# Second attention: the next tokens' sums one step sooner, and GpSimd's normalisation placed behind the next keys

**Trace summary.** How to read it: one execution, slowest core, us unless ns; L and a number is a source line. 1 busy time by engine, 2 the same in 40 slices (tenths; PEclk the granted TensorE clock), 3 DMA queues, 4 the chain that set the end, 5 groups by cost and what they waited for, 6 DMA issues and landing times.

```text
span 300.3 us, 5454 instructions
## 1 busy us (share of the span) xinstructions
PE 274.9 (92%) x1646; PEld 206.9 (69%) x1646; DVE 235.3 (78%) x661; ACT 132.1 (44%) x275; POOL 85.7 (29%) x161
## 2 busy tenths in 40 slices
PE   6699899989989979959899899899999999999993
PEld 5488666657657656549788788788866676676661
DVE  4887889958988989788878888787578779776572
ACT  1398452251242242387556576565432332422320
POOL 7467020100281122352744843942100100100000
PEclk9999999999999999999999999999999999999999
DMA  6910058284063063000000000000242240530640
GB/s 193 354 73 1 4 155 239 59 235 127 20 194 104 20 191 101 1 0 2 2 1 2 0 2 3 0 2 1 70 144 70 102 148 35 172 108 19 233 140 35
DMA packets 15066, 25.26 MB, mean 84 GB/s; under 512 B 2341, under 2 KB 4339, under 8 KB 14835
## 3 DMA queue, kind: packets, MB, share of 16 engines
q1 hardware_dynamic: 12968, 23.88, 25.3%
q10 hardware_dynamic: 2072, 1.07, 1.3%
HBM read 22.98 MB, written 1.25 MB: 81 GB/s over the span
## 4 chain that ended last, share of the span: by engine, by line
PE 71%; DMA 9%; DVE 8%; POOL 4%; issue 4%; ACT 2%; SPq 1%; POOLq 0%; DVEq 0%
PE S L543 25%; PE Ybank L565 16%; PE Ybank L714 10%; DMA CR<-comb_rows 4%; PE S L690 3%; PE bank L700 3%; DMA comb_rows<-ct 2%; DMA X<-in_x 2%; PE Tb L483 2%; PE Ybank L700 2%; POOL KT L355 1%; PE Tb L677 1%; PE bank L581 1%; PE Tb L589 1%; PE Tb L728 1%
## 5 line engine op out<-in xcount | busy, mean ns | idle before, releaser
L862 ACT ACTIVATE sg<-S 128x512 f32<-128x512 f32 x64 | 38.1, 596 | 71.0 <-PE S L543 64.0
L1206 DVE TENSOR_TENSOR hb<-sg,CR 128x512 f32<-128x512 f32 x64 | 45.2, 706 | 13.5 <-issue 5.0
L1199 DVE TENSOR_TENSOR sg<-sg,S 128x512 f32<-128x512 f32 x64 | 43.5, 680 | 3.5 <-PE S L543 2.1
L338 POOL TENSOR_TENSOR rstd<-ve,mhalf 128x4 f32<-128x4 f32 x11 | 11.1, 1012 | 108.0 <-DVE ve L1053 108.0
L714 PE MATMUL Ybank<-VX,pt 128*128 128x128 f32 (+1 forms) x320 | 40.9, 275 | 0.0
L714 PEld LDWEIGHTS Ybank<-VX,pt 128*128 128x128 f32 (+1 forms) x320 | 38.4, 192 | 0.4
L543 PE MATMUL S<-xh,WBH 128*128 128x512 f32 x64 | 33.2, 518 | 3.3 <-DVE sg L1199 3.0
L543 PE MATMUL S<-xh,UPH 128*128 128x512 f32 x64 | 36.1, 565 | 0.0
L565 PE MATMUL Ybank<-hb,downw 128*128 128x512 f32 x64 | 32.9, 598 | 0.4 <-DVE hb L1206 0.4
L565 PE MATMUL Ybank<-hb,W2T 128*128 128x512 f32 x64 | 32.9, 598 | 0.1
L1337 DVE TENSOR_REDUCE cmx<-S 128x8 f32<-128x616 f32 x32 | 25.4, 794 | 4.7 <-PE S L690 4.4
(11 more groups left out here) (164 smaller groups left out, 503.7 us busy)
## 6 DMA issues: line engine op xcount, KB each, us to landing
CR<-comb_rows SPq DMA_DIRECT2D x64, 128.0 KB, 3.1
CR<-comb_rows SPq DMA_DIRECT2D x32, 256.0 KB, 3.4
w13raw<-in_w SPq DMA_DIRECT2D x1, 1088.0 KB, 11.2
X<-in_x SPq DMA_DIRECT2D x4, 256.0 KB, 7.0
upraw<-in_up SPq DMA_DIRECT2D x4, 256.0 KB, 4.7
out_x<-X SPq DMA_DIRECT2D x4, 256.0 KB, 3.4
cT<-in_ctxT SPq DMA_DIRECT2D x2, 308.0 KB, 6.0
CN<-in_ctx SPq DMA_DIRECT2D x1, 616.0 KB
```

Source lines behind the costliest of these rows:

```text
L862: A(sg[:, k % 2, :], Gb[k % 2][:], ACT.Silu).then_inc(m.s_done, 1)
L1199: V.tensor_tensor(sg[:, k % 2, :], sg[:, k % 2, :], Ub[k % 2][:], ALU.mult).then_inc(m.t2, 1)
L1206: V.tensor_tensor(hb[:, k % 2, :], sg[:, k % 2, :], CR[:, k % RING, :], ALU.mult).then_inc(m.h_done, 1)
```

**Timings so far.**

| what | before |
|---|---|
| median of 3 runs (lowest, highest) | 301.14 us (301.1, 302.26) |
| profiled execution: time, span | 302.13 us, 300.3 us |
| TensorE busy | 274.9 us (92%) |
| VectorE busy | 235.3 us (78%) |
| ScalarE busy | 132.1 us (44%) |
| GpSimd busy | 85.7 us (29%) |

**Computes.**

```python
x = x + tanh(g_xattn[0]) * _L0_xattn_ref(_layernorm(x), ctx_1024, W, b)
x = x + tanh(g_ffn[0])   * _L0_ffn_ref(_layernorm(x), ...)          # 16 experts, top 4, one shared
x = x + tanh(g_xattn[1]) * _L1_xattn_ref(_layernorm(x), ctx_1024, Wq, bq, Wk, bk, Wv, bv, Wo, bo)
x = x + tanh(g_ffn[1])   * _L1_ffn_ref(_layernorm(x), ...)          # 8 experts, top 2

def _layernorm(x):                      # over the last axis, 128 wide
    m, v = mean(x), var(x)
    return (x - m) / sqrt(v + 1e-5)

def _L1_xattn_ref(query, ctx, ...):     # the second attention: 16 heads of 8
    q, k, v = query @ Wq.T + bq, ctx @ Wk.T + bk, ctx @ Wv.T + bv
    attn = softmax(einsum('bhqd,bhkd->bhqk', q * 8 ** -0.5, k))
    return einsum('bhqk,bhkd->bhqd', attn, v) @ Wo.T + bo
```

**Patch.** On GpSimd, the bias is added in step t = 1 behind the keys instead of in t = 0; centring and scaling are called in step t = 3, behind that step's keys and ahead of its values, instead of in t = 2. On VectorE, the sums (`bn_stats`) that `norm_stats` takes in t = 2 of the groups 1 and 2 are taken at the end of t = 3 of the group before. In group 0 all of `norm_stats` stays in t = 2. The work done is the same.

```diff
--- before.py
+++ after.py
@@ -424,13 +424,14 @@
                 for t in range(GB):
                     if not (last and t >= GB - 2):
                         expand_keys(GB * g + t + 2, t % 2)
+                    if t == 1:
+                        add_bo(g)
+                    if t == GB - 1 and not last:
+                        norm_apply(2 * NG + 3 + g, (g + 2) % NG)
                     if not (last and t == GB - 1):
                         place_values(GB * g + t + 1, (t + 1) % 2)
-                    if t == 0:
-                        add_bo(g)
                     if t == 2 and not last:
                         inv_std(2 * NG + 3 + g)
-                        norm_apply(2 * NG + 3 + g, (g + 2) % NG)
 
             inv_std(NG + 3)
             inv_std(NG + 4)
@@ -1041,10 +1042,14 @@
             def xt(g, t):
                 return X[:, bass.ds(g * GT + t * P, P)]
 
-            def norm_stats(n, g):
+            def norm_sums(n, g):
                 for t in range(GB):
                     i = V.bn_stats(st[:, t, :], xt(g, t))
                 i.then_inc(stats, 1)
+
+            def norm_stats(n, g, summed=False):
+                if not summed:
+                    norm_sums(n, g)
                 wait_apart(dve, stats, n)
                 for t in range(GB):
                     i = V.bn_aggr(mv[:, t, :], st[:, t, :])
@@ -1394,7 +1399,9 @@
                     if t == 1 and last:
                         route_add(mD, 0)
                     if t == 2 and not last:
-                        norm_stats(2 * NG + 3 + g, (g + 2) % NG)
+                        norm_stats(2 * NG + 3 + g, (g + 2) % NG, summed=g > 0)
+                    if t == GB - 1 and g + 1 < NG - 1:
+                        norm_sums(2 * NG + 4 + g, (g + 3) % NG)
 
             def c_ahead(k):
```

**Outcome.** The kernel now needs 1.1% less time.

The changed kernel took 298.13 us (median; 297.57 to 299.69, 6 runs) beside 301.19 us of the kernel before (301.05 to 303.7, 6 runs). The ratio is 0.9892, with a 95% interval of 0.9864 to 0.9919: 3.2 us less, between 2.4 and 4.1 us. The profiled execution took 299.69 us with a span of 297.9 us. The ratios of the experiments stand beside further runs of the kernel before: a median of 301.82 us in 23 runs (300.87 to 303.97 us), with a 24th of 1471.05 us left out.

What follows compares the result with a forecast made beforehand. TensorE sets the pace in the second attention, and each engine's order decides where it idles. Gains of 1.8 + 1.1 less 0.6 us give 2.3 us, so 301.1 becomes 298.8 us, range 298.0 to 300.5 us.

Steps and rivals of the forecast that it cites:

- The keys: Second attention, t = 3 of three groups: starting GpSimd's key spreading before centring and scaling removes 0.6 us each, 1.8 us.
- The sums: Second attention, groups 1 and 2: taking VectorE's sums earlier removes TensorE's 0.47 us wait for On, 1.1 us in all.
- The cost of the moved sums: End of t = 3, groups 0 and 1: VectorE's idle time shrinks, 0.3 us lost at each, 0.6 us in all.
- The ways to the other side: Sums delay maxima and update twice, scaling delays TensorE three times: 5.3 us against 2.9, near 303.5 us; slower 0.06.
- the later scaling: GpSimd, three groups: centring and scaling end 1.2 us later, still ahead of their transposition.
- The bias: GpSimd's bias, moved later, falls into that engine's idle time; no cost was counted.

**Why the prediction found the two waits and missed a cost.**

**The main cause.** In the last step (t = 3) of each of the first three groups of the second attention, TensorE stood idle for keys that GpSimd had queued behind another group's centring and scaling, and for an output (On) that VectorE normalised behind another group's sums. Both waits were an order of work and not an amount: VectorE was busy for 235.3 us before and 235.0 us after, GpSimd for 85.7 and 85.6 us. With both gone the step t = 3 fell from 5.93 to 4.57 us in groups 1 and 2, and to 5.27 us in group 0, where the sums stayed: 3.3 us between the same two blocks of scores (65.00 to 61.67 us), against 3.2 us by the ratio of the times (0.9892, of 301.14 us).

**The keys: right, a little small.** The prediction gave their wait the 0.6 us of idle time that the timeline prints beside the scores, in brackets, three times: 1.8 us. With centring and scaling moved alone the three steps lost 0.66 us each and the stretch 1.96 us, and the kernel took 299.46 us. The bracket is 0.59 us. The other 0.07 us is an overlap that a wait takes away: the scores, when nothing holds them, start 0.07 us before the end that the profile gives the matmuls ahead (169.10 + 1.28 - 170.31 in the changed kernel).

**The sums: the wait was right, its size was not.** The prediction gave their move 1.1 us in two groups. On top of the moved keys it gave 1.37 us (63.04 to 61.67 us), 0.69 us for each bracket of 0.47 us. Here the overlap that comes back is 0.17 us (166.51 + 0.66 - 167.00), and the turn of On lasts 0.27 and not 0.33 us: 0.47 + 0.17 + 0.06 = 0.70 us. The prediction had the better number in hand: it measured the step t = 3 as 1.36 us longer than the step t = 2 with the same work of TensorE, and then priced the brackets (0.47 + 0.59 = 1.06 us) and a tenth or so. What a cured step loses is the difference to the same step without the waits, here all of the 1.36 us.

**The cost of the moved sums: the step that failed.** The prediction said that VectorE's idle time at the end of t = 3 shrinks, and estimated 0.3 us lost at each of two places, 0.6 us in all. The steps t = 0 behind them took 5.39 and 5.40 us, as before: nothing was lost. With centring and scaling moved alone, VectorE waits 0.34 and 0.20 us for TensorE in this place, so the sums of 0.86 us are indeed 0.32 us longer than its idle time. But what they push back is not what TensorE waits for. On is ready 1.04 us behind the start of the scores and no longer 0.69 us, and TensorE turns it at 1.27 us in both kernels. VectorE also starts instructions that wait for nothing 0.08 us before the end of the one ahead (the sums at 170.00 last to 170.86, the reciprocal starts at 170.78). The second idle time takes up the rest: the maxima are pushed back by 0.06 us only (from 0.89 to 0.95 us behind the start of the scores), and the update of X not at all: 3.35 us behind the start of the scores both before (174.77 - 171.42) and after (173.66 - 170.31). A second set of sums in the same place shows that there is little more room: each step t = 0 behind it then took 0.65 us longer, and the kernel took 300.44 us, of which the two steps account for 1.3 us. The Trainium skill (VectorE: DVE Perf Modes, section Two Vector instructions with no wait between them) has a rule for which vector instructions are held until all earlier ones have finished, and the same page (section The DRAIN you can't avoid) says that one that is not held starts earlier. The starts of 0.08 us before the end agree with that.

Together: 1.8 + 1.1 - 0.6 = 2.3 us was forecast, 1.96 + 1.37 - 0 = 3.33 us was measured. The three errors, 0.6 us by the cost, 0.27 us by the sums and 0.16 us by the keys, went the same way, and the forecast of 298.8 us (298.0 to 300.5 us) was too high: the median was 298.13 us, and by the ratio to the kernel before 297.9 us, just under the range.

**What the prediction did not see.** It treated the two parts as a sum. With the sums moved alone, the kernel took 300.85 us, and the stretch gained 0.61 us instead of 1.37: the wait for the keys grew from 0.59 to 0.98 us. The keys stood last in the step, so 0.39 of the 0.69 us gained ahead of them was given back there. Only 0.30 us a step stayed, because GpSimd's inverse deviation, which waits for VectorE, could start that much sooner and the keys with it. The 1.1 us that the prediction gave to the sums would not have come from them alone; it was there because the keys were moved too.

**The ways to the other side.** The prediction held the later scaling to be harmless, and it was: it ended 2.7 us ahead of its transposition. The bias, which GpSimd adds one step later, was held to be free too, and the steps t = 0 and t = 1 are the same with it in either place. The Trainium skill (Perfetto Trace Analysis, section Optimization Strategy) says to find the gaps on the contended engine, to look up the semaphore and the slice that end each, and to make that dependency start sooner or end faster. This case agrees: both gaps went when what they waited for was started sooner. The runs also show that the two gaps of one step depend on each other: the later one removed alone gave 0.66 us a step, the earlier one alone 0.30 us.

**What to carry to other kernels.**

Size a wait by the difference between the step that has it and the same step without it, not by the idle time in its bracket: here 1.36 us against 1.06 us. Where an engine waits twice in a step, for two engines, cure the later wait first or both at once; here the earlier one alone made the later one longer (0.59 to 0.98 us) and gave 0.30 us of its 0.69 us. When work is moved, add up the idle time of its engine at the new place and the slack of what it feeds: 0.86 us of sums cost nothing where VectorE had 0.54 us of idle time and the normalised output 0.58 us to spare; 0.23 us of that was left, and the next 0.78 us cost 0.65 us.

**What the runs showed of the hardware that was not expected.**

The two profiles of the changed kernel have the same steps in the table, but spans of 297.9 and 296.4 us. In the first the granted clock of TensorE fell at the start of the second attention. Stretches of 4 us of the first profile; the columns are the length, busy us (and count) of PE, PEld, DVE, ACT and POOL, the granted clock, DMA's share and GB/s:

```profile
128.00:132.00 4.00, 2.78 (x32) 2.17 (x33) 3.50 (x6) 3.57 (x6) 1.82 (x4) 1.00 0.00 0
132.00:136.00 4.00, 2.85 (x29) 2.45 (x28) 3.59 (x5) 2.68 (x5) 0.92 (x1) 0.81 0.02 4
136.00:140.00 4.00, 4.00 (x27) 3.87 (x25) 1.73 (x4) 2.48 (x6) 0.00 (x0) 0.76 0.00 0
140.00:144.00 4.00, 4.00 (x46) 3.70 (x45) 3.75 (x8) 2.57 (x6) 2.04 (x6) 1.00 0.00 0
```

The means of 0.81 and 0.76 are a mix of its two levels, 2.4 and 1.2 GHz; ahead of the fall TensorE was busy 2.78 of 4 us. In the second profile it was busy 2.77 of the same 4 us, and all four stretches have 1.00: TensorE's busy time just before does not tell the two apart.

The cost can be read from the same instructions in both profiles. The scores that stand ahead of the fall start at 133.62 us in the first and at 133.24 us in the second, 0.38 us apart; the ones behind it start at 140.20 and 138.19 us, 2.01 us apart. So 1.6 us were lost while the clock was down, about the 1.5 us by which the spans differ. Ten matmuls that mix values (L715) took 2.15 us there (from 136.09) and 1.28 us in the second profile (from 134.94). A fall does not always cost that much: the profile with the sums moved alone had 0.70 and 0.88 from 128 to 136 us, and its scores started at 138.15 us. This is one reason to read a change of this size from its steps.
